# Two mixtures of experts and their norms, laid out with two batches on 64 partitions each

**Trace summary.** How to read it: one execution, slowest core, us unless ns; L and a number is a source line. 1 busy time by engine, 2 the same in 40 slices (tenths; PEclk the granted TensorE clock), 3 DMA queues, 4 the chain that set the end, 5 groups by cost and what they waited for, 6 DMA issues and landing times. The chain is left out here.

```text
span 831.4 us, 15122 instructions
## 1 busy us (share of the span) xinstructions
PE 709.6 (85%) x5936; PEld 550.3 (66%) x5936; DVE 483.4 (58%) x943; ACT 353.2 (42%) x842; POOL 267.6 (32%) x259
## 2 busy tenths in 40 slices
PE   3465988899999999999883999869999999984896
PEld 0144777798888888888763776546666666654674
DVE  2355574957768686686544333345777777733343
ACT  2032452444444435444222766434555555431342
POOL 7911333444443453435322122213222222012121
PEclk9999958999999999999965999966999999965799
DMA  8000000000000000000000000000000000000000
GB/s 297 5 1 0 2 1 2 1 2 2 2 1 2 2 2 2 2 2 1 2 1 0 1 2 2 1 0 1 2 1 1 1 1 2 1 0 1 4 11 14
DMA packets 4559, 7.80 MB, mean 9 GB/s; under 512 B 3528, under 2 KB 3528, under 8 KB 4232
## 3 DMA queue, kind: packets, MB, share of 16 engines
q10 hardware_dynamic: 576, 5.07, 1.6%
q1 hardware_dynamic: 3912, 1.76, 0.8%
HBM read 6.28 MB, written 0.55 MB: 8 GB/s over the span
## 5 line engine op out<-in xcount | busy, mean ns | idle before, releaser
L949 POOL TENSOR_TENSOR STD<-STD,NN 91x492 f32<-91x492 f32 (+1 forms) x96 | 103.8, 1098 | 161.0 <-DVE NN L1083 137.7
L703 PE MATMUL PS<-NN 128*91 128x123 f32 (+1 forms) x768 | 88.8, 267 | 9.5 <-DVE NN L1083 8.7
L703 PE MATMUL PS<-ST 128*91 128x123 f32 x768 | 93.3, 273 | 4.1 <-ACT ST L867 2.4
L703 PEld LDWEIGHTS PS<-NN 128*91 128x91 f32 x768 | 80.6, 159 | 18.8 <-DVE NN L1083 15.6
L1083 DVE SCALAR_TENSOR_TENSOR NN<-ST,PS 91x492 f32<-91x492 f32 x96 | 61.7, 660 | 53.1 <-PE PS L703 52.9
L703 PEld LDWEIGHTS PS<-ST 128*91 128x91 f32 x768 | 84.2, 160 | 10.8 <-ACT ST L867 4.1
L875 ACT ACTIVATE STD<-ST 91x492 f32<-91x492 f32 (+1 forms) x96 | 51.4, 562 | 49.7 <-DVE ST L1089 49.5
L1558 PE MATMUL PS<-QR,KA 128*128 128x270 f32 x256 | 71.8, 410 | 0.0
L1672 DVE TENSOR_SCALAR CL<-PS,K 128x270 f32<-128x270 f32 x144 | 65.6, 495 | 9.8 <-PE PS L1558 4.1
L1089 DVE SCALAR_TENSOR_TENSOR ST<-PS,STD 91x492 f32<-91x492 f32 (+1 forms) x96 | 55.9, 600 | 15.4 <-POOL STD L949 7.9
L1368 ACT ACTIVATE GE<-PS,FB 128x270 f32<-128x270 f32 x128 | 52.0, 487 | 23.6 <-PE PS L1333 23.6
(11 more groups left out here) (300 smaller groups left out, 1424.7 us busy)
## 6 DMA issues: line engine op xcount, KB each, us to landing
MB<-mat ACTq DMA_DIRECT2D x1, 2304.0 KB, 12.6
TP<-taps ACTq DMA_DIRECT2D x1, 1204.0 KB, 14.7
WI<-wide ACTq DMA_DIRECT2D x1, 890.0 KB, 5.7
MA<-mat ACTq DMA_DIRECT2D x1, 550.0 KB, 7.3
out<-OS SPq DMA_DIRECT2D x8, 45.0 KB
CO<-const SPq DMA_DIRECT2D x1, 324.0 KB, 3.6
XA<-xpatch SPq DMA_DIRECT2D x1, 256.0 KB, 2.7
CO<-const SPq DMA_DIRECT2D x1, 256.0 KB, 3.1
```

Of the source, the lines that this page charges most:

```text
L703: last = nc.tensor.matmul(PS[0:NL, PINV + q, h % 4 * SW + c0:(h % 4 + 1) * SW], x[:, h, 0:NL], x[:, h, c0:SW], start=True, stop=True)
L949: nc.gpsimd.tensor_tensor(TD[:, 4 * q:4 * q + 4, c0:SW], SA[:, 4 * q:4 * q + 4, c0:SW], NN[0:NL, 4 * q:4 * q + 4, c0:SW], ALU.subtract).th ...
```

**Timings so far.**

| | us |
|---|---|
| time of the profiled execution | 833.37 |
| its span | 831.4 |
| PE busy in the span | 709.6 (85%) |
| DVE, ACT, POOL busy | 483.4, 353.2, 267.6 |
| 475 to 525, inside the first mixture: PE, ACT, DVE busy of 50.0 | 50.0, 33.8, 19.6 |
| 430 to 460, its norm and router: PE busy of 30.0, granted clock | 17.2, 0.56 |
| 545 to 560, norm of the second attention: PE busy of 15.0, granted clock | 7.9, 0.63 |
| 560 to 700, second attention: PE busy of 140.0, granted clock | 135.4, 0.94 |
| 740 to 770, last norm and router: PE busy of 30.0, granted clock | 16.7, 0.50 |
| 770 to 831, second mixture: PE, ACT, DVE busy of 61.0, granted clock | 51.6, 23.2, 22.8, 0.92 |

**Computes.**

```python
h = h + _L0_ffn_ref(_layernorm(h), ...)   # 8 experts 64 -> 256 -> 64, exact gelu, top 2 by softmax(x @ Wr + br)
h = h + _L1_attn_ref(_layernorm(h), ...)  # 8 heads, exp(-gamma * squared distance)
h = h + _L1_ffn_ref(_layernorm(h), ...)   # 4 experts 64 -> 128 -> 64 -> 64, relu, top 2 by x @ gW + gb
                                          # plus a shared layer 64 -> 64 -> 128 -> 64
# inside _L0_ffn_ref
probs = softmax(xt @ Wr + br);  top_p, top_idx = top_k(probs, 2);  weights = top_p / top_p.sum(-1)
xn = (xt - mu) * rsqrt(var + eps);  xe = xn * ln_g[e] + ln_b[e]
y = gelu(xe @ W1[e] + b1[e]) @ W2[e] + b2[e]
out = sum over the two chosen experts of weights * y
```

**Modification.** The eight batches become four pairs: one batch of a pair on partitions 0 to 63, the other on 64 to 127. Norms work on 128 partitions, with one statistic per token and batch. The first layers are plain F32 matmuls on 64 rows each, one per batch, with no split of their input or weights; later steps take both batches in one instruction of ACT, DVE or POOL (540 elements). The router's logits are taken from the centred input and scaled afterwards; its chain on DVE runs while PE and ACT begin the first layers, in the first mixture four steps (of four hidden products) ahead. Sum and norm for the second attention are done inside the first mixture for three pairs, and behind it for the last. The split into high and low for the second attention moves to POOL at the head of every batch. Second mixture: norm, router and layers are one block, with a ring of four double banks of PSUM. Its excerpts:

```diff
+        BP = B // 2
+        KT = 2 * NT
+        KS = BP * KT
...
+        XM = sb("XM", [128, BP, NP])
+        WT = sb("WT", [128, BP, NP], F32R)
...
+        def centre(p, bank):
+
+            return nc.tensor.matmul(PS[:, bank, 0:NP], CO[:, C_CEN:C_CEN + 128], HT[:, p, :], start=True, stop=True)
...
+        def logits(p, weights, n):
+
+            for g in range(NT):
+                c = (p * NT + g) * 2 * n
+                last = nc.tensor.matmul(PS[0:TT, LOGITS, c:c + 2 * n], LCE[:, p, tiles(g)], weights, start=True, stop=True)
+            return last
...
+        def norm_pe(pe, tag, weights, n):
+
+            for p in range(BP):
+                centre(p, p).then_inc(sem(tag + "_centred"), 1)
+            for p in range(BP):
+                pe.wait_ge(sem(tag + "_squared"), p + 1)
+                variances(p, VARS, KT * p).then_inc(sem(tag + "_var"), 1)
+                pe.wait_ge(sem(tag + "_kept"), p + 1)
+                logits(p, weights, n).then_inc(sem(tag + "_logit"), 1)
+            for p in range(BP):
+                pe.wait_ge(sem(tag + "_widened"), p + 1)
+                if p >= 2:
+                    pe.wait_ge(sem(tag + "_done"), p - 1)
+                spread(p, 4 + p % 2).then_inc(sem(tag + "_spread"), 1)
...
+        STEPS, LAG, HOLD = BP * PAIRS, 4, 6
...
+                def hidden(p, j):
+                    n = 2 * E0 * p + j
+                    if j == 0:
+                        pe.wait_ge(sem("d_done"), p + 1)
+                    need(pe, ("m_g", n - 1))
+                    for o, half in enumerate(HALVES):
+                        last = nc.tensor.matmul(PS[:, HIDDEN + 2 * (j % 2) + o, 0:NP], MF[half, j * 128:(j + 1) * 128],
+                                                XM[half, p, :], start=True, stop=True)
+                    last.then_inc(sem("m_h"), 1)
...
+                def weights(s, t):
+                    p, q = divmod(t, PAIRS)
+                    need(pe, ("m_wb", t), ("r_low", BP))
+                    for o in range(2):
+                        r = 4 * o + q
+                        last = nc.tensor.matmul(PS[:, GATE + o, 0:NP], SEL[:, r * 128:(r + 1) * 128], WT[:, p, :],
+                                                start=True, stop=True)
+                    last.then_inc(sem("m_w"), 1)
+
+                def outputs(t):
+                    p, q = divmod(t, PAIRS)
+                    need(pe, ("m_yw", t), ("m_g", 2 * E0 * p + 4 * q + 4))
+                    for o in range(2):
+                        for k in range(2):
+                            for c in range(2):
+                                g = 4 * q + 2 * c + k
+                                last = nc.tensor.matmul(PS[c * D:(c + 1) * D, OUT + o, 0:NP],
+                                                        WI[:, X_F2 + g * D:X_F2 + (g + 1) * D], GE[:, ring(p, g), o, :],
+                                                        start=k == 0, stop=k == 1)
+                    last.then_inc(sem("m_y"), 1)
...
+                norm_pe(pe, "d", WI[:, X_RB:X_RB + 2 * E0], E0)
+                for s in range(STEPS + LAG):
+                    t = s - LAG
+                    for p in range(BP - 1):
+                        if after(s, p) == 0:
+                            need(pe, ("m_s", 3 * (p + 1)), ("m_wb", t))
+                            halves(GATE, YA[:, p % 2, :, :], True, True).then_inc(sem("f_half"), 1)
+                        if after(s, p) == 1:
+                            need(pe, ("f_sum", p + 1), ("m_wb", t))
+                            centre(p, GATE).then_inc(sem("f_centred"), 1)
+                        if after(s, p) == 2:
+                            need(pe, ("f_squared", p + 1), ("m_wb", t))
+                            variances(p, GATE + 1, 0).then_inc(sem("f_var"), 1)
+                    if s == LAG:
+                        pe.wait_ge(sem("r_w"), 1)
+                        pe.wait_ge(sem("d_done"), BP)
+                        for p in range(BP):
+                            turned(p, E0, 4 + p).then_inc(sem("r_turned"), 1)
+                    if s < STEPS:
+                        for k in range(4):
+                            hidden(s // PAIRS, 4 * (s % PAIRS) + k)
+                    if s >= LAG:
+                        for p in range(BP - 1):
+                            if after(s, p) == 0:
+                                need(pe, ("f_sum", p + 1))
+                            if after(s, p) == 1:
+                                need(pe, ("f_kept", p + 1))
+                            if after(s, p) == 2:
+                                need(pe, ("f_lv", p + 1))
+                        weights(s, t)
+                        outputs(t)
+                    if s == STEPS + 2:
+                        for p in range(2):
+                            need(pe, ("f_widened", p + 1), ("m_g", 2 * E0 * BP))
+                            spread(p, 2 + p).then_inc(sem("f_spread"), 1)
+                    if s > STEPS:
+                        own_sum(s - STEPS - 1)
+                own_sum(PAIRS - 1)
+                need(pe, ("f_sum", BP))
+                centre(BP - 1, 1).then_inc(sem("f_centred"), 1)
+                need(pe, ("f_squared", BP), ("m_wb", STEPS))
+                variances(BP - 1, GATE + 1, 0).then_inc(sem("f_var"), 1)
+                for p in (2, 3):
+                    need(pe, ("f_widened", p + 1), ("m_yw", STEPS))
...
+                def gelu(p, j):
+                    n = 2 * E0 * p + j
+                    s = PAIRS * p + j // 4
+                    need(act, ("m_h", n + 1), ("m_y", s - HOLD + 1))
+                    nc.scalar.activation(GE[:, ring(p, j), :, :], PS[:, HIDDEN + 2 * (j % 2):HIDDEN + 2 * (j % 2) + 2, 0:NP],
+                                         ACT.Gelu, bias=FB1[:, j:j + 1]).then_inc(sem("m_g"), 1)
...
-                for c in range(NCH):
-                    if c >= 2:
-                        pe.wait_ge(sem("halves_in"), c - 1)
-                    nc.tensor.matmul(PS[0:D, 6 + c % 2, 0:CH], CO[:, C_II:C_II + D], chunk(YA, c, 128),
-                                     start=True, stop=True).then_inc(sem("halves"), 1)
-                ln_pe(pe, "c", lambda c: chunk(HT, c, KP), (sem("halves_in"), NCH), NCH, CH)
...
-                    nc.gpsimd.tensor_copy(XK[:, 0:N], XM[:, bass.ds(i * 2 + o, 1), 0:N].rearrange("p a n -> p (a n)")
-                                          ).then_inc(sem("d_x"), 1)
+                    x = XM[HALVES[o], i, 0:N]
+                    high, low = XK[HALVES[o], 0:N], XK[HALVES[1 - o], 0:N]
+                    nc.gpsimd.tensor_copy(high, x).then_inc(sem("d_high"), 1)
+                    pool.wait_ge(sem("d_high"), 2 * i + o + 1)
+                    nc.gpsimd.tensor_tensor(low, x, high, ALU.subtract).then_inc(sem("d_x"), 1)
...
+        FIRST = ("first0", "first1", "shared1", "first2", "first3", "shared2")
+        LATER = ("second0", "second1", "gate0", "gate1", "third0", "third1", "final")
+        BY_ACT = ("first0", "first2", "shared1", "second0", "gate0", "gate1", "final")
+        mixed = lambda a, b: [x for pair in itertools.zip_longest(a, b) for x in pair if x]
+        stage = lambda names, p: [(name, p) for name in names]
+        ORDER = (stage(FIRST, 0) + stage(FIRST, 1) + [("turn", 0), ("turn", 1)]
+                 + mixed(stage(LATER, 0), stage(FIRST, 2)) + mixed(stage(LATER, 1), stage(FIRST, 3))
+                 + mixed(stage(LATER, 2), stage(LATER, 3)))
+        TURN = {use: n for n, use in enumerate(ORDER)}
...
+                def first(p, e):
+                    if e == 0:
+                        need(pe, ("h_done", p + 1))
+                    bank = room(f"first{e}", p)
+                    for o, half in enumerate(HALVES):
+                        w = W_E1 + e * 128
+                        last = nc.tensor.matmul(PS[:, bank + o, 0:NP], MA[half, w:w + 128], XM[half, p, :], start=True, stop=True)
+                    last.then_inc(sem("g_full"), 1)
...
+                def later_and_first(p, ahead):
+                    second(p, 0)
+                    first(ahead, 0)
+                    second(p, 1)
+                    first(ahead, 1)
+                    gate(p, 0)
+                    shared1(ahead)
+                    gate(p, 1)
+                    first(ahead, 2)
+                    third(p, 0)
+                    first(ahead, 3)
+                    third(p, 1)
+                    shared2(ahead)
+                    final(p)
+
+                norm_pe(pe, "h", WI[:, X_GW:X_GW + 2 * E1], E1)
+                firsts(0)
+                firsts(1)
+                turn(0)
+                turn(1)
+                later_and_first(0, 2)
+                later_and_first(1, 3)
+                for q in range(2):
+                    for p in (2, 3):
+                        second(p, q)
+                for q in range(2):
+                    for p in (2, 3):
+                        gate(p, q)
+                for q in range(2):
```

(195 more changed lines are left out.)

657 lines of the change are left out of this document (283 added, 374 removed).

**After the run.** The edit saved 4.6% of the run time.

The kernel takes 793.4 us (median of 11 runs, 786.8 to 803.7) against 829.8 us (10 runs of the kernel before), a ratio of 0.954 with a 95% interval of 0.950 to 0.958. That ratio leaves out the two slowest executions of the changed kernel (799.0 and 803.7 us); the profiled one took 798.4 us, 5 us above the median, with a span of 796.6 us.

A forecast was written before the change was run, and what follows sets the result against it. PE was taken to bound the first mixture, and chains leaving PE idle or at a low clock the stretches around both mixtures. Terms: 15 + 12 - 4 + 34 = 57 us gained, so 773 us, range 750 to 798.

The forecast's parts named there:

- the whole 16.6 and 15.8 us: Before the two mixtures: stretches from each router's read to the first product, 16.6 and 15.8 us, taken as hidden by overlap.
- The two largest terms: Second mixture with its norm and router, gain 34 us; first mixture with its norm and router, gain 15 us.
- two others: Second norm begun inside the first mixture, gain 12 us; split on POOL in the second attention, loss 4 us.
- Norm, router and first mixture gain 15 us: First mixture stays at 78 to 86 us; router's 16.6 us runs beside leading steps, norm loses an output: gain 15 us.
- Beginning the second norm inside gains 12 us: Before the second attention: three of four pairs done inside the mixture, about 10 of 22.9 us remain, gain 12 us.
- F32 products on row halves overlap and cost what the split pairs did: First mixture: F32 products on separate 64-row halves should overlap, costing PE about what the split pairs did.
- The strongest case for a slower kernel: Row halves run in turn, 29 us in first mixture; gelu waits halve the clock in both mixtures, 50 more: near 852.
- PE waits for the gelus: First mixture steps: four wide gelus cost 3.0 us, and two PSUM buffers make PE wait for them in part.
- The split on POOL costs the second attention 4 us: Second attention: the split on POOL lengthens each batch's head, loss 4 us.
- The second mixture stage, norm included, gains 34 us: Second mixture: router's 15.8 us hidden, norm some 4 us shorter, layers from 61.5 to about 45: gain 34 us.
- The step that failed: Second mixture's layers: 540-wide evictions and two interleaved chains should cut 61.5 us to about 45.

**Why the kernel became faster, and by less than forecast.**

**The main cause.** The kernel went from 829.8 to 793.4 us because the three stretches between the large stages, in which PE idled or ran at a granted clock of 0.51 to 0.70, became short. In the profiled runs, norm and router ahead of the first mixture went from 38.7 to 18.3 us, sum and norm ahead of the second attention from 25.0 to 10.9, norm and router ahead of the second mixture from 37.1 to 14.5: 57.1 us. The first mixture gave back 19.1 (79.2 to 98.3), the second won 1.7. The first attention, whose code is the same, ended 4.9 us later in that run, which no other kernel with this code showed (413.7 to 417.2 us).

**What in those stretches.** Making the first layers of both mixtures wait for the router cost 6.2 and 6.3 us there, and 15 us of time in all (808.3 us). So of the 43.0 us that the two norm and router stretches lost, 12.5 are the overlap of the router's DVE chain. Another 17.6 are what stood between the router's last step and the first product before (447.9 to 456.3 and 760.6 to 769.9 us: turning and splitting the weights and a barrier) and stands there no longer, even with that wait. The remaining 12.9 are by subtraction the norm: one output instead of two, logits taken from the centred input between the variance products. This last share was not tried alone. The forecast put the whole 16.6 and 15.8 us between the routers' first read and the first product down to overlap; overlap is worth 6.2 and 6.3 of them. The turning and splitting between chain and first product went away by other means, so this error hardly shows in the time.

**The forecast, point by point.** It said 773 us in a range of 750 to 798. The time is inside, the gain was 36.4 us instead of 57. The two largest terms failed, by 13.7 and 9.7 us in the profile, and two others came out 2.1 and 4.0 us better; the range of 48 us was wide enough to hold that, and the sum behind 773 us was not what held.

- *Norm, router and first mixture gain 15 us, the mixture itself staying at 78 to 86 us.* Together 117.9 us became 116.6, a gain of 1.3. This term failed. The forecast's own terms, 16 steps of 4.6 us and four leading ones of 3, make 85.6 us, the top of its 78 to 86. A step of two batches takes 5.21 to 5.86 us; from the first hidden product it is 13.9 us for the four leading steps (instead of 12), 1.0 for turning the router weights, 65.9 for the twelve full steps and 17.5 for the four that drain the loop, 98.3 in all. The omitted cost is chiefly the next norm inside the loop: PE was called busy throughout, and yet the work put into it was priced at nothing. With that norm moved behind the mixture the stretch took 88.5 us. Its sixteen steps then took 74.3 us against 73.6 forecast, but by luck: a full step took 5.21 us and a draining one 2.9, both put at 4.6. Of the 9.3 us by which these 88.5 exceed the 79.2 of before, 5.2 are the twelve full steps (5.21 us against 4.78 for two batches); the others lie in the leading and draining steps.
- *Beginning the second norm inside gains 12 us.* The way to the second attention did shrink by 14.1 us, but the norm inside is not what pays: behind the mixture it makes that way 17.8 us, 6.9 longer, and the mixture 9.8 shorter (785.9 us in all, with an interval that overlaps that of the changed kernel). By stages the placement costs 2 to 3 us. PE had nothing to spare in the middle of the loop (busy 56.8 of 60.7 us), and in the last four steps the norm's small pieces on DVE hold PE up.
- *F32 products on row halves overlap and cost what the split pairs did.* Right. With the old form of the products in the new order a step took 5.09 us instead of 5.22. With both batches on the same rows, so that nothing overlaps (a kernel that leaves out the odd batches' hidden layer), the kernel took 824.9 us and nearly the whole gain was gone. The strongest case for a slower kernel, row halves that run one after the other for 29 us and a half clock for 50 more, was thus right in kind: the rows cost about 19 us there and the lower clock about 16. But the clock stayed low while PE was busy without a break, not while it waited for gelus. The Trainium skill, page "TensorE: Matmul & The Clock Gate", section "Part 3: Packing small matmuls — row/col tiling", says that small matmuls on distinct tiles of the array, row groups among them, run at the same time; the trace agrees, with four matmuls in about 1.1 us against 2.0 on the same rows.
- *PE waits for the gelus.* It does, 0.36 us a step. Putting other products between the hidden ones removed this wait and made an undisturbed step 0.22 us shorter (4.99 us), but left the mixture at 98.3 us: more changes between row and column halves took about 0.5 us of what the wait had cost, and new waits for DVE (0.88 us once, 0.30 us in two steps) and longer steps around the norm's pieces took the rest. The kernel took 791.1 us, the same within the noise.
- *The split on POOL costs the second attention 4 us.* It costs that stage nothing: 172.3 and 172.4 us. The added subtraction (0.70 us, eight times) is off the path but for the first batch, where it stands in the 10.9 us before.
- *The second mixture stage, norm included, gains 34 us.* It gained 24.3. The forecast's own terms, 15.8 us for the router, 4 for the norm and 61.5 - 45 for the layers, add up to 36, not 34. Norm and router gave 22.6 against the 20 forecast. The layers, put at 45 us, take 59.8. The step that failed took them as bound by waits, though PE was busy 51.6 of 61 us before: wider evictions and two interleaved chains can't remove PE's work. After the change it is busy 48.7 of 59.8.

**What to carry to other kernels.**

Price a restructured stage from the busy time of its fullest engine first: wide evictions and interleaving shorten only idle stretches, and work moved from a gap into a full stage is paid there (here 9.8 us in the mixture for 6.9 saved behind it). Where a router or norm chain stands alone between two PE-bound stages, overlapping it pays, and so does everything taken out between the chain and the first product. Two F32 products on separate 64-row halves can replace two split products each at nearly equal cost (5.22 against 5.09 us a step here), as long as consecutive ones keep to distinct halves.

**What the runs showed of the hardware.**

The same code ran at different clocks from kernel to kernel. The norm before the first mixture took 18.3 us at a granted clock of 0.51 in one and 15.1 us at 0.66 in another that differed only later in the program, and even without the two slowest the changed kernel's times spread over 11.6 us (786.8 to 798.4). With the products of a pair on the same rows PE was busy without a break from 431 us on and still had 0.50 of its clock (1.2 GHz) until about 470 us; in the changed kernel, after a similar norm but with short waits, it had full clock from 447 us on, 6 us after the first hidden product (1.00 in the window 447 to 450 us). In the kernel whose mixtures wait for the router, the second mixture fell back to 0.50 between 770 and 772 us, soon after PE had waited 1.65 us for POOL; in the changed kernel a wait of 1.64 us at the same place was followed by 1.00. Which property of the stream decides this stays open.
